# Two lanes of an audio tower moved half a turn apart, in five scenes with tabled step orders and split PSUM banks

## The diff under test

The ten layers are cut into two halves, four and six layers. The lanes are half a turn apart: while one lane is in the first half, the other is in the second. This gives five scenes, a "head" (lane 0 alone, first half), "even" and "odd" in a loop of seven, "last", and an "end" (lane 1 alone, second half); all engines meet after each. Within a scene the steps of the two lanes are mixed on each engine by a table of run lengths for that engine (one lane's steps, then the other's, by turns); steps are finer than before. The heads' scratch (`prob`, `mc_t`, `q2_t`, `o_t`) is still shared by the lanes, so that their attentions don't overlap. The seven ring banks become a ring of four for the first half and a ring of two for the second, all taken one bank at a time; the freed one, `acc_bank`, takes the sums over experts, and `heads_bank` keeps the heads. Instructions that read 1,024 columns of PSUM become two of 512. One ReLU of ffn0 moves from VectorE to ScalarE, and `perm` moves from `prob_t` into the lane's arena.

```diff
-STAGES = ["tok", "sparse", "ffn0", "l1", "ffn1", "l2", "causal", "ffn2", "l3", "ffn3"]
+EARLY = 4
+HALVES = (("tok", "sparse", "ffn0", "l1"), ("ffn1", "l2", "causal", "ffn2", "l3", "ffn3"))
+SCENES = {"head": ((0, 0),), "even": ((0, 1), (1, 0)), "odd": ((1, 1), (0, 0)), "last": ((0, 1), (1, 0)), "end": ((1, 1),)}
+MERGE = {
...
+    "act": "1 1 1 1 1 8 4 2 5 5 1 18 2 9 1 2 1 3 1 1 1 4 1 2 1 3 3 20 1 3 2 4 2 1 19 4 11 3 4 1 2 6 4 4 1 1 5 3 6 1 2 1 3 "
+           "5 5 1 2 1 1 3 1 21 1 13",
...
+    "pool": "0 1 2 2 7 3 2 2 3 1 1",
+}
...
-def in_turn(lanes_steps):
-
-    live = list(lanes_steps)
-    while live:
-        live = [steps for steps in live if next(steps, "end") != "end"]
+def merged(lanes_steps, order):
+
+    side = 0
+    for run in map(int, order.split()):
+        for _ in range(run):
+            next(lanes_steps[side % len(lanes_steps)], None)
+        side += 1
+    for steps in lanes_steps:
+        for _ in steps:
+            pass
...
-        turned_t = ctx.enter_context(nc.psum_tensor("turned_bank", [P, 512], F32))
-        pair = Halves("pair", pair_t, turned_t, [turn_semaphore(f"half{i}_filled") for i in range(7)],
...
+        acc_t = ctx.enter_context(nc.psum_tensor("acc_bank", [P, 512], F32))
...
+        singles = [t[:, 512 * j:512 * j + 512] for t in pair_t for j in range(2)]
+        pools = [banks("early", singles[0:EARLY]), banks("late", singles[EARLY:6])]
+        bank = {st: pools[half] for half in range(2) for st in HALVES[half]}
+        heads_bank = banks("heads", [heads_t[:, :]])
...
+        def play(eng, name, stages):
+
+            def lane_program(L, half):
+                for st in HALVES[half]:
+                    yield st
+                    yield from stages(st, L)
+
+            def scene(which):
+                enter(which)
+                merged([lane_program(lanes[n], half) for n, half in SCENES[which]], MERGE[name])
+                next_turn(eng, name)
+
+            scene("head")
+            with eng.Fori(0, TURNS - 1) as turn:
+                scene("even")
+                scene("odd")
+            scene("last")
+            scene("end")
...
             def experts_weighted(st, L, E):
 
-                for a in range(E // 2):
-                    dve.wait_ge(*pair.read(st, L.n, ("h", a)))
-                    weighted(st, L, a, L.hid[:, 2 * a % 8:2 * a % 8 + 2, :].rearrange("p a c -> p (a c)"))
+                for e in range(E):
+                    dve.wait_ge(*bank[st].read(st, L.n, "h", e))
+                    weighted(st, L, e, L.hid[:, e % 8, :])
                     yield
```

More of the change, by code:

```diff
@@ L131, in at, with __init__ @@
     def at(self, *event):
-        assert not self.known or (self.name, event) in self.known, (self.name, event)
-        return self.sem, self.known.get((self.name, event), 1)
+        key = (self.name, self.scene, event)
+        assert not self.known or key in self.known, key
+        return self.sem, self.known.get(key, 1)
 class Banks:
[L143 to L152, removed]
+    def __init__(self, name, tiles, filled, freed, known, noted):
+        self.name, self.tiles, self.known, self.noted = name, tiles, known, noted
+        self.filled_sems, self.freed_sems = filled, freed
@@ L154, in take, with enter @@
+    def enter(self, scene):
+        self.scene, self.place = scene, {}
+        self.order = self.noted.setdefault((self.name, scene, "order"), [])
+        sums = [0] * len(self.tiles)
+        for at, key in enumerate(self.known.get((self.name, scene, "order"), ())):
+            b = at % len(self.tiles)
+            sums[b] += self.known.get((self.name, scene, "readers", key), 0)
+            self.place[key] = (b, at // len(self.tiles) + 1, sums[b])
     def take(self, pe, *key):
-        n = len(self.order)
@@ L157, in take @@
-        if n >= len(self.slots):
-            pe.wait_ge(*self.read(*self.order[n - len(self.slots)]))
+        at = len(self.order)
+        if at >= len(self.tiles):
+            pe.wait_ge(*self.read(*self.order[at - len(self.tiles)]))
         self.order.append(key)
-        return self.slots[n % len(self.slots)]
+        return self.tiles[at % len(self.tiles)]
     def where(self, key):
@@ L166, in view @@
     def view(self, *key):
-        return self.slots[self.where(key)[0]]
+        return self.tiles[self.where(key)[0]]
     def fill(self, *key):
@@ L173, in filled @@
     def filled(self, *key):
-        slot, uses, _ = self.where(key)
-        return self.filled_sems[slot], uses
+        b, uses, _ = self.where(key)
+        return self.filled_sems[b], uses
     def free(self, *key):
-        self.noted[(self.name, "readers", key)] = self.noted.get((self.name, "readers", key), 0) + 1
+        readers = (self.name, self.scene, "readers", key)
+        self.noted[readers] = self.noted.get(readers, 0) + 1
         return self.freed_sems[self.where(key)[0]], 1
@@ L182, in read @@
     def read(self, *key):
[L184 to L234, removed]
@@ L482, in last, with schedule @@
             return strips_in_turn(st, name, tile)[-1]
-        def run_schedule(st, do):
+        def schedule(st, do, piece):
             units = len(ATT[st])
[L487 to L490, removed]
+            yield "attention"
+            for step in range(4 * units + 11):
+                for what in PIECES[st].get(step, ()):
+                    yield from piece(what)
                 for name, *strip_no in ORDER[st][step % 4]:
@@ L529, in wait_xt @@
-            def wait_xt(st, n, src):
[L530 to L537, removed]
+                for k, parts in ((0, (0, 1)), (1, (2,))):
+                    ps = bank[st].take(pe, st, n, "turn", src, k).bitcast(BF16)
+                    for j, s in enumerate(parts):
+                        for t in range(NT):
+                            mm = pe.transpose(ps[:, j * 512 + t * P:j * 512 + (t + 1) * P],
+                                              L.parts[:, src * NT + t, 2 * s:2 * s + 2, :].rearrange("p a d -> p (a d)"),
+                                              identb[:, :])
+                    mm.then_inc(*bank[st].fill(st, n, "turn", src, k))
+                    yield
@@ L539, in values, with project @@
+            def wait_xt(st, n, src):
+                for k in range(2):
+                    pe.wait_ge(*bank[st].read(st, n, "turn", src, k))
+            def project(st, L, key, src, w, rows=P):
+                ps = bank[st].take(pe, st, L.n, *key)
+                mm3(pe, ps[0:rows, 0:512], SW(*w), L.xt[src]).then_inc(*bank[st].fill(st, L.n, *key))
             def values(st, L, src, w, cols):
-                ps = pair.take(pe, st, L.n, "v", src)
+                ps = bank[st].take(pe, st, L.n, "v", src)
@@ L566, in piece, with attention @@
                 else:
                     w = ("t_" if st == "tok" else "l1_") + what[0]
-                    project(st, L, what, src, [(w, 128 * g, 128 * g + 128) for g in range(2)])
-            def attention(st):
-                units = ATT[st]
+                    for g in range(2):
+                        project(st, L, (what, g), src, (w, 128 * g, 128 * g + 128))
+                        yield
+                yield
+            def attention(st, L):
+                n, units = L.n, ATT[st]
+                for src in range(3 if st == "tok" else 1):
+                    yield from turn_features(st, L, src)
+                for what in PIECES[st][-1]:
+                    yield from piece(st, L, what)
@@ L724, in sparse @@
-                yield
+                        mm = pe.transpose(ps[0:m, t * P:(t + 1) * P], pv[:, t, c * P:c * P + m], W("ident"))
+                    mm.then_inc(*bank[st].fill(st, n, "pt", c))
+                    yield
+                pe.wait_ge(*bank[st].read(st, n, "xs"))
+                for b in range(6):
+                    ps = bank[st].take(pe, st, n, "scan", b)
+                    s0, s1 = 3 * b, min(3 * b + 3, NST)
+                    o = ps[:, 0:(s1 - s0) * TOPK]
+                    pe.matmul(o, L.hid[:, 7, 0:P], scan_t[:, s0:s1, :].rearrange("p n t -> p (n t)"), start=True, stop=False)
+                    pe.matmul(o.rearrange("p (n t) -> p n t", t=TOPK)[:, :, P:TOPK], L.hid[0:TAIL, 7, P:2 * P],
+                              scan_t[0:TAIL, s0:s1, 0:TAIL], start=False, stop=True).then_inc(*bank[st].fill(st, n, "scan", b))
+                    yield
@@ L730, in sparse @@
                 yield
                 pe.wait_ge(*pe_req.at(st, n, "xo"))
[L733 to L734 removed]
+                for c in range(2):
+                    pe.wait_ge(*bank[st].read(st, n, "pt", c))
+                ps = bank[st].take(pe, st, n, "back")
                 for t in range(NT):
@@ L825, in ffn_relu @@
                 yield
-                for a in range(4):
-                    first(a)
+                for e in range(8):
+                    inner(e)
                     yield
@@ L862, in l2_attn @@
+                wait_xt(st, n, 0)
+                for w_k in ("q", "k"):
```

(204 more changed lines are left out.)

832 lines of the change are left out of this document (390 added, 442 removed), and 10 rows, old and new, of tables (MERGE, PIECES).

## What the kernel has to compute

```python
x_origin, x_emap, x_lbp = jnp.split(x, 3, axis=1)          # tok: 2 x cross attention, 8 heads of 8
h = cross_attn(x_origin, x_emap) + cross_attn(x_origin, x_lbp)
h = sparse(h)     # tanh, projection, importance by softmax, top 153 rows, convolution, scan, rows put back
h = ffn0(h)       # shared MLP + top 2 of 4 experts
h = l1(h)         # attention, 8 heads of 8, diagonal masked
h = ffn1(h)       # layernorm, top 2 of 8 experts, gelu
h = l2(h)         # attention, one head of 64
h = causal(h)     # attention, 4 heads of 16, rotary, causal
h = ffn2(h)       # top 2 of 8 experts, silu(x w1) * (x w3)
h = l3(h)         # attention, one head of 64
out = ffn3(h)     # top 2 of 16 experts, relu
```

## Baseline

| | us | share of the span |
|---|---|---|
| median of 3 runs | 6333.43 | |
| the profiled execution | 6331.5 | |
| its span, first to last instruction | 6329.2 | |
| PE (TensorE) busy | 4557.5 | 72% |
| DVE (VectorE) busy | 3706.8 | 59% |
| ACT (ScalarE) busy | 2194.9 | 35% |
| POOL (GpSimd) busy | 262.5 | 4% |

### Profiler output for the unedited kernel

How to read it: one execution, slowest core, us unless ns; L and a number is a source line. 1 busy time by engine, 2 the same in 40 slices (tenths; PEclk the granted TensorE clock), 3 DMA queues, 4 the chain that set the end, 5 groups by cost and what they waited for, 6 DMA issues and landing times.

```text
span 6329.2 us, 69905 instructions
## 1 busy us (share of the span) xinstructions
PE 4557.5 (72%) x26128; PEld 2105.6 (33%) x26240; DVE 3706.8 (59%) x9277; ACT 2194.9 (35%) x3839; POOL 262.5 (4%) x228
## 2 busy tenths in 40 slices
PE   2776867768667677676776777767777677876777
PEld 1233332333323333233332333333333333323243
DVE  6655556655666556665566555756457564575655
ACT  1523234232343334332343323423234242342423
POOL 0000000000000000000000000000000000000000
PEclk9977878778887788876887868878788787887878
DMA  4000000000000000000000000000000000000000
GB/s 82 1 1 1 1 8 1 1 1 1 8 1 1 1 1 8 1 1 1 1 8 1 1 1 1 8 1 1 1 1 8 1 1 1 1 3 1 1 1 2
DMA packets 48215, 24.46 MB, mean 4 GB/s; under 512 B 42347, under 2 KB 46699, under 8 KB 47723
## 3 DMA queue, kind: packets, MB, share of 16 engines
q1 hardware_dynamic: 47851, 19.66, 1.6%
HBM read 15.24 MB, written 4.42 MB: 3 GB/s over the span
## 4 chain that ended last, share of the span: by engine, by line
PE 64%; DVE 25%; ACT 5%; issue 4%; DMA 1%; POOL 1%; SPq 0%; DVEq 0%
PE pair L619 8%; PE pair L591 7%; PE heads_bank L642 7%; PE pair L436 4%; PE pair L435 4%; PE pair L437 4%; DVE mc_t L1482 3%; PE pair L524 3%; PE heads_bank L841 2%; PE pair L879 2%; PE pair L720 2%; PE heads_bank L961 2%; PE pair L760 2%; PE turned_bank L619 2%; DVE arena L1425 2%
## 5 line engine op out<-in xcount | busy, mean ns | idle before, releaser
L1482 DVE TENSOR_REDUCE mc_t<-pair 128x1 f32<-128x512 f32 (+3 forms) x1552 | 954.4, 659 | 373.8 <-PE pair L591 251.5
L1027 ACT ACTIVATE prob_t<-pair 128x512 f32<-128x512 f32 (+3 forms) x1528 | 800.4, 574 | 726.0 <-PE pair L619 396.2
L591 PE MATMUL pair<-arena 32*128 32x512 f32 (+3 forms) x3104 | 1008.8, 667 | 15.5 <-DVE prod L1842 14.6
L524 PE MATMUL pair<-identb,arena 128*128 128x128 bf16 x2304 | 266.4, 306 | 1014.9 <-ACT arena L1008 647.4
L619 PE MATMUL pair<-q_t,arena 32*128 32x512 f32 (+3 forms) x3056 | 944.3, 619 | 0.0
L524 PEld LDWEIGHTS pair<-identb,arena 128*128 128x128 bf16 x2304 | 229.4, 141 | 1042.9 <-ACT arena L1008 690.6
L1237 POOL TENSOR_TENSOR stat<-stat,minus_half 128x4 f32<-128x4 f32 (+1 forms) x224 | 262.3, 1173 | 6059.2 <-DVE stat L1427 5958.0
L1008 ACT ACTIVATE arena<-arena 128x512 bf16<-128x512 bf16 (+1 forms) x160 | 114.5, 716 | 1074.4 <-DVE arena L1440 1074.4
L642 PE MATMUL heads_bank<-prob_t,arena 128*9 128x512 f32 (+4 forms) x3584 | 455.3, 580 | 22.3 <-ACT prob_t L1027 16.8
L1621 DVE TENSOR_TENSOR arena<-arena,pair 128x1024 f32<-128x1024 f32 (+1 forms) x304 | 348.1, 1188 | 196.7 <-PE pair L760 195.4
L436 PE MATMUL pair<-xt,w_ab 128*128 128x512 bf16 (+2 forms) x1040 | 433.0, 416 | 15.2 <-issue 14.9
(11 more groups left out here) (330 smaller groups left out, 7073.6 us busy)
## 6 DMA issues: line engine op xcount, KB each, us to landing
x<-in_x SPq DMA_DIRECT2D x16, 384.0 KB, 4.7
prob_t<-in_split SPq DMA_DIRECT2D x6, 512.0 KB, 3.5
skew<-prob_t SPq DMA_DIRECT2D x1, 2264.0 KB, 26.4
whole<-in_whole SPq DMA_DIRECT2D x1, 2099.0 KB, 7.5
out<-rows SPq DMA_DIRECT2D x16, 128.0 KB, 2.0
scan_t<-skew SPq DMA_DIRECT2D x1, 1224.0 KB, 6.6
rope<-in_whole SPq DMA_DIRECT2D x8, 64.0 KB, 7.0
prob_t<-in_split SPq DMA_DIRECT2D x16, 32.0 KB, 3.3
```

Source lines behind the costliest of these rows:

```text
L524: mm = pe.transpose(ps[:, s * 512 + t * P:s * 512 + (t + 1) * P], L.parts[:, src * NT + t, 2 * s:2 * s + 2, :].rearrange("p a d -> p (a d) ...
L591: mm = pe.matmul(ps[:, 0:cols], q[strip(h), it * P:(it + 1) * P], k[strip(h), 0:cols], start=True, stop=st != "causal")
L1027: act.activation(pb, ps, ACT.Exp, scale=0.25 if st == "causal" else 1.0).then_inc(*pair.free(st, i, "e", jt, h))
L1482: dve.tensor_reduce(neg, ps, AX.X, ALU.max, negate=True).then_inc(*pair.free(st, i, "m", it, h))
```

## Timing with the edit

New time over old: 1.1254, so slower.

The changed kernel takes 7133.98 us (median of 4 runs, 7118.81 to 7140.39) against 6336.61 us before: a ratio of 1.1254, 95% interval 1.1233 to 1.1274. It is 797 us slower; 5,220 had been forecast.

What follows compares the result with a forecast made beforehand. VectorE's 231 us was taken as a scene's floor, 305 us estimated; 107 us up to the first turn, a head of 290, 15 × 305 = 4,575 and an end of 250 made 5,222; prediction 5,220 us, range 4,850 to 5,700.

Steps and rivals of the forecast that it cites:

- no engine fills the turn: One turn before, 778.00 us: TensorE busy for 569.26 us, VectorE for 456.42, ScalarE for 273.64.
- one lane's attention would fill the other's chains: Setting one lane's attention beside the other's small VectorE steps makes a turn two scenes, 17 in all, 15 of them full.
- No arithmetic goes away: Whole kernel: the new order keeps all work; TensorE's 569 us a turn were carried over to the scenes.
- would be 455 at the full clock: TensorE's 569 us a turn, at a mean clock of 0.80, would be 455 at full clock, 228 a scene.
- VectorE would be busy for 76% of a scene: Full scene: fixed engine order and four banks and two instead of seven keep it above 231 us, at 305 us.
- the 231 us taken from VectorE: Floor of a scene: VectorE's 463 us a turn, some 6 us of it gained from split operations, or 231 a scene.
- The estimate of 305 us for a scene: Each of the 15 full scenes was put at 305 us, 4,575 us in all.
- The head, forecast at 290: First scene, with one lane alone, put at 290 us; the end, also one lane, at 250.
- VectorE's and ScalarE's terms: VectorE gains some 6 us a turn from split operations; ScalarE 20 more table loads, 26 us on 137, with room.
- The way named to the other side: Late half on two banks waits for evictions, its chain takes 420 us a scene, kernel 6,947 us; slower: chance 0.06.

## Looking back

### Why the prediction was wrong

**The main cause.** The change took TensorE's parallel matmuls apart. Before, 800 score matmuls a turn, each on 32 of TensorE's 128 rows, ran up to four side by side, fed by a ring of seven PSUM banks; afterwards the lane in the attention has four banks, and often one score tile runs alone. With each moment shared out evenly among the matmuls that run in it, a score matmul costs 0.294 us of TensorE instead of 0.173. Sums over experts, on 64 of 128 columns, ran in pairs, one of each lane, when the lanes were in step; half a turn apart they have no partner, and one costs 0.55 us instead of 0.29. TensorE's busy time rose from 569 us a turn to 733 for two scenes, with the same matmuls. The bank count alone, put into the old kernel (scores on four of its seven banks), makes that kernel 567 us slower (6335 to 6903 us); the sums alone, put on the same columns, 237 us (6337 to 6574 us). These two are costs in the old order of lanes, and their sum need not be the 797 us of the whole change, which also filled 90 us of TensorE's idle time per turn.

**What bounds the kernel, and the gain.** The prediction said that no engine fills the turn and that one lane's attention would fill the other's chains. That happened: TensorE's idle time fell from 209 to 119 us, and a full scene of 427 us does the work of a head and an end that take 594 alone.

**The step that failed: "No arithmetic goes away", so TensorE's 569 us "would be 455 at the full clock", 228 a scene.** It took busy time for an amount of work. Busy time is a union, the time in which at least one matmul runs: while TensorE was busy, 2.7 matmuls ran at a time on average in the turn before and 2.2 in the two scenes after, and the time with only one running rose from 120 to 266 us. So 569 us was the price at that overlap, and the change, which cuts the banks, acts on the overlap. The prediction did name the smaller rings, but let them cost only through a guess that VectorE would be busy for 76% of a scene; what they do to TensorE's own time stood at nothing. The second half of the step, the full clock, failed too: the scenes were granted 0.82, the turn 0.80. So TensorE needs 367 us of a scene, and the 231 us taken from VectorE was not the bound.

**The estimate of 305 us for a scene** rested on that bound and came out at 427; 15 times the 122 us between them is 1,830 of the 1,914 us by which the forecast missed. The head, forecast at 290, took 299, and the end 295 instead of 250.

**VectorE's and ScalarE's terms were harmless.** VectorE gained 12 us where 6 were forecast. ScalarE loads its tables 66 times in the whole kernel instead of 41; 20 more in each scene had been allowed for.

**The way named to the other side** had nearly the time (6,947 us against 7,134) and another mechanism: the late half, held back by two banks, taking 420 us. Alone, on two banks, that half takes 295 us, and 24 us less with six; a third bank for it, taken from the scores, made the kernel 8,498 us. The early half's scores lacked banks.

The Trainium skill has the rule: "TensorEngine Tiling (Array Packing)", Restrictions and Gotchas, Gotcha 1, says that row tiling increases the pressure on PSUM, and that different row tiles write to different banks. The traces agree: a score matmul costs 0.173 us with seven banks and 0.248 with four, in the same order. Another page of the Trainium skill, "TensorE: Matmul & The Clock Gate", has in its table on why this matters for kernels that matmuls with few output columns run beside each other when each has a column group of its own; the traces agree, with 0.29 us for a matmul of the sums when the two lanes' sums lie on different columns and 0.49 when they lie on the same.

**What stays open.** In the full scenes a score costs 0.294 us, in the old order with four banks 0.248. Mixing may have a part in that: between other matmuls, runs of scores are 4.7 long on average instead of 8.9. But alone in the head, unmixed, they also cost 0.291, so it is not settled; the difference is 37 us in two scenes. What the granted clock adds to either figure was not separated. Nor is the number of banks shown to be all of it in the head: with six banks there a score still costs 0.236, against 0.173 with two lanes on seven. Whether the lanes half a turn apart would win with enough banks was not tried: of the eight banks that the kernel uses, the sums and the heads hold two. With five banks for the first half, and without the sums over experts, the changed kernel still took 6605 us, more than the 6337 of the whole kernel before.

### What to carry to other kernels

Before treating TensorE's busy time as fixed work, count how many matmuls run at a time (starts within hundredths of a microsecond, "x4" in the time of "x2"): small tiles that run beside each other are work that a new order can lose. Where each tile holds a bank until it has been read, as here, a ring must hold the tiles in flight and those being read; a cut from seven banks to four for the scores cost 9% by itself. An order that fills an engine's idle time wins only if its busy time stays: here 90 us of TensorE's idle time were filled, and its busy time grew by 164. When two streams are moved apart in time, ask what they did together on one engine.

### What the runs showed of the hardware

With matmuls taken out of the kernel, the granted clock was lower. A stretch of 94 us of a full scene, late in it, where one lane is in its last attention with heads and the other among the last experts; in the changed kernel:

```profile
1170.00:1264.00 94.00, 77.05 (x305) 22.18 (x305) 48.15 (x97) 26.20 (x47) 2.65 (x2) 0.92 0.03 7
```

and in the changed kernel without the matmuls of the sums over experts (one run):

```profile
1170.00:1263.00 93.00, 75.61 (x230) 21.23 (x226) 37.73 (x75) 24.48 (x44) 2.65 (x2) 0.59 0.03 7
```

TensorE is busy for 82% of the first and 81% of the second, and the clock is 0.92 with the sums, 0.59 without: without them more of it is at the lower level, 1.2 GHz, while scores, on 32 rows, take 44 of TensorE's 76 us. The profile's share of busy time does not show this fall coming. Nor does it tell the clock in a stretch of 40 us of the changed kernel with the causal attention: TensorE is busy for 34 us, 85% of it, and the clock is 0.50, the lower level throughout:

```profile
1000.00:1040.00 40.00, 34.12 (x135) 14.48 (x134) 16.26 (x32) 8.77 (x20) 1.01 (x1) 0.50 0.00 0
```
